# A Mamba block: D x moved to VectorE, a ring of three for C and xc, and one dBx product in four turned by TensorE

### Which function is being tuned?

```python
xc = silu(causal_conv(x_main))                    # 256 channels
ssm = xc @ x_proj_w.T + x_proj_b                  # B (16), C (16), delta (1)
dt = softplus(delta);  A = -exp(A_log)
def step(h, ts):
    dA = exp(A[None] * dt[:, :, None])
    dBx = dt[:, :, None] * B_t[:, None, :] * x_t[:, :, None]
    h = dA * h + dBx
    y = einsum('bdn,bn->bd', h, C_t) + D * x_t
y = (y * silu(z)) @ out_proj_w.T + out_proj_b
```

### What was edited?

D x is no longer a product that starts y on TensorE: VectorE adds `D * xc` to the turned y in PSUM, ahead of the gate, so xc is kept one half longer (a ring of three). The first state's transposes now start y. C_rep holds three groups of four states, where it held four, and the loads are reordered. The fourth state of each group has no diagonal: ScalarE multiplies token-major x by B dt, and TensorE transposes that into dbx_ps. dt goes to DRAM in 16-byte pieces for each partition, where it was 4-byte ones; the tokens then lie in another order in dt_rep, and the exponentials read it at a stride.

```diff
+    SELECTED = GROUP - 1
+    C_RING = 3
+    XC_RING = 3
...
-                if f > 0:
-                    sp.wait_ge(hc_ready, N * (f - 1) + GROUP * (q + 1))
+                turn = GROUPS * f + q
+                at = GROUP * (turn % C_RING)
+                if turn >= C_RING:
+                    sp.wait_ge(hc_ready, GROUP * (turn - C_RING + 1))
...
-                sp.dma_start(dt_dram[f:f + 1, :].rearrange("a (c p) -> p (a c)", p=P), dt_tok[:, :],
-                             allow_slow_non_contiguous=True).then_inc(dt_stored, 16)
+                sp.dma_start(dt_dram[f:f + 1, :].rearrange("a (p c) -> p (a c)", p=P), dt_tok[:, :]).then_inc(dt_stored, 16)
...
-                A.activation(dA[:, j % DA_RING, m, :], dt_rep[:, g % 2, :], ACT.Exp,
+                A.activation(dA[:, j % DA_RING, m, :].rearrange("p (c t) -> p c t", c=CH), dt_rep[:, g % 2, :].rearrange("p (t c) -> p c t", c=CH), ACT.Exp,
                              scale=A_neg[:, m, n:n + 1]).then_inc(dA_ready, 1)
+
+            def dbx_by_token(g, q, c):
+                n = GROUP * q + SELECTED
+                if c == 0:
+                    act.wait_ge(Bdt_ready, g + 1)
+                    if q == 0:
+                        act.wait_ge(x_tok_ready, 2 * (g + 1))
+                    if N * g + n >= GROUP:
+                        act.wait_ge(dbx_placed, 2 * (N * g + n - GROUP + 1))
+                last = A.activation(dbx_tok[:, c, :], x_tok[:, g % 2, c, :], ACT.Copy,
+                                    scale=Bdt_tok[:, g % 2, n, c:c + 1])
+                if c == CH - 1:
+                    last.then_inc(dbx_tok_ready, 1)
...
+                    if g is not None and u % (2 * GROUP) in (1, 2, 3, 4):
+                        dbx_by_token(g, u // (2 * GROUP), u % (2 * GROUP) - 1)
...
+            def skip_x(e, m):
+                if m == 0:
+                    dve.wait_ge(y_turned, e + 1)
+                link(V.scalar_tensor_tensor(y_ps[:, m, :], xc[:, e % XC_RING, m, :], columns[:, 6 + m:7 + m], y_ps[:, m, :],
+                                            ALU.mult, ALU.add))
...
                     if e is not None and u == 7:
+                        skip_x(e, 0)
+                        skip_x(e, 1)
+                    if e is not None and u == 8:
                         gate(e, 0)
                         gate(e, 1)
...
+                if n % GROUP == SELECTED:
+                    pe.wait_ge(dbx_tok_ready, j // GROUP + 1)
                 for c in range(CH):
-                    last = T.matmul(dbx_ps[:, m, c * P:(c + 1) * P], x_tok[:, g % 2, c, m * P:(m + 1) * P],
-                                    sel_B[:, j // GROUP % SEL_RING, n % GROUP * CH + c, :], start=True, stop=True)
+                    if n % GROUP == SELECTED:
+                        last = T.transpose(dbx_ps[:, m, c * P:(c + 1) * P], dbx_tok[:, c, m * P:(m + 1) * P], ident[:, :])
+                    else:
+                        last = T.matmul(dbx_ps[:, m, c * P:(c + 1) * P], x_tok[:, g % 2, c, m * P:(m + 1) * P],
+                                        sel_B[:, j // GROUP % SEL_RING, n % GROUP * CH + c, :], start=True, stop=True)
...
-            def start_y(g, b):
-                if g > 0:
-                    pe.wait_ge(gated, BLKS * (g - 1) + b + 1)
...
-                for c in (2 * b, 2 * b + 1):
-                    for m in range(BLKS):
-                        T.matmul(y_slice(c, m), xc[:, g % 2, m, c * P:(c + 1) * P], D_diag[:, m, :],
-                                 start=(c == 2 * b and m == 0), stop=False, skip_group_check=True)
...
             def sum_states(j, b):
+                g, n = j // N, j % N
+                if n == 0:
+                    if g > 0:
+                        pe.wait_ge(gated, BLKS * g)
...
-                                        is_transpose=True, start=False, stop=(j % N == N - 1), skip_group_check=True)
+                                        is_transpose=True, start=(n == 0 and c == 2 * b and m == 0),
+                                        stop=(n == N - 1), skip_group_check=True)
```

More of the change, by code:

```diff
@@ L102, in mamba_fp4_ffn_kernel @@
         A_neg = sb("A_neg", [P, BLKS, N])
-        D_diag = sb("D_diag", [P, BLKS, P])
         ssm_bias = sb("ssm_bias", [SSM, 1])
@@ L109, in mamba_fp4_ffn_kernel @@
         xT = sb("xT", [P, TAPS - 1 + SEQ])
-        xc = sb("xc", [P, 2, BLKS, HALF])
+        xc = sb("xc", [P, XC_RING, BLKS, HALF])
         gate_z = sb("gate_z", [P, 3, BLKS, HALF])
@@ L121, in mamba_fp4_ffn_kernel @@
         dt_tok = sb("dt_tok", [P, CH])
-        sel_B = sb("sel_B", [P, SEL_RING, GROUP * CH, P])
-        C_rep = sb("C_rep", [P, N, HALF])
+        sel_B = sb("sel_B", [P, SEL_RING, SELECTED * CH, P])
+        dbx_tok = sb("dbx_tok", [P, CH, DI])
+        C_rep = sb("C_rep", [P, C_RING * GROUP, HALF])
         dA = sb("dA", [P, DA_RING, BLKS, HALF])
@@ L191, in mamba_fp4_ffn_kernel @@
         C_stored = sem("C_stored")
-        C_loaded = [sem(f"C_loaded{q}") for q in range(GROUPS)]
+        C_loaded = [sem(f"C_loaded{q}") for q in range(C_RING)]
         stored = sem("stored")
@@ L227, in mamba_fp4_ffn_kernel @@
         sel_ready = sem("sel_ready")
+        dbx_tok_ready = sem("dbx_tok_ready")
         dbx_placed = sem("dbx_placed")
@@ L270, in mamba_fp4_ffn_kernel @@
         SET_CONV_ROWS, SET_CONV_W, SET_COLUMNS, SET_TAPS, SET_BIAS, SET_CONV_W1, SET_TAP_T = 1, 10, 11, 13, 15, 16, 17
-        SET_XPROJ, SET_Z, SET_DVE = 18, 19, 23
+        SET_XPROJ, SET_Z, SET_DVE = 18, 19, 21
         FFW_LINKS = 10 * -(-(FW + FF) // (4 * P))
@@ L311, in load_C, with store_dt @@
                     sp.wait_ge(C_stored, 16 * (f + 1))
-                if f > 0:
-                    sp.wait_ge(hc_ready, N * (f - 1) + GROUP * (q + 1))
-                sp.dma_start(C_rep[:, GROUP * q:GROUP * (q + 1), :].rearrange("p n t -> p (n t)"),
+                turn = GROUPS * f + q
+                at = GROUP * (turn % C_RING)
+                if turn >= C_RING:
+                    sp.wait_ge(hc_ready, GROUP * (turn - C_RING + 1))
+                sp.dma_start(C_rep[:, at:at + GROUP, :].rearrange("p n t -> p (n t)"),
                              C_dram[f:f + 1, GROUP * q * HALF:GROUP * (q + 1) * HALF].partition_broadcast(P))\
-                    .then_inc(C_loaded[q], 16)
+                    .then_inc(C_loaded[turn % C_RING], 16)
+            def store_dt(f):
+                sp.wait_ge(dt_chain, 4 * (f + 1))
+                sp.dma_start(dt_dram[f:f + 1, :].rearrange("a (p c) -> p (a c)", p=P), dt_tok[:, :]).then_inc(dt_stored, 16)
             def spread_dt(f):
-                sp.wait_ge(dt_chain, 4 * (f + 1))
-                sp.dma_start(dt_dram[f:f + 1, :].rearrange("a (c p) -> p (a c)", p=P), dt_tok[:, :],
-                             allow_slow_non_contiguous=True).then_inc(dt_stored, 16)
                 sp.wait_ge(dt_stored, 16 * f)
@@ L363, in _ @@
                 early, f, g, e, e3 = half(s + 1), half(s), half(s - 1), half(s - 2), half(s - 4)
-                if g is not None:
-                    load_C(g, GROUPS - 1)
+                if g is not None and g > 0:
+                    load_C(g, 2)
                 if e3 is not None:
                     store(e3)
+                if g is not None:
+                    load_C(g, 3)
+                if f is not None:
+                    store_C(f)
                 if e is not None and e + 1 < HALVES:
                     load_x_epi(e + 1)
-                if f is not None:
-                    store_C(f)
-                    load_C(f, 0)
                 if early is not None and early + 1 < HALVES:
@@ L376, in _ @@
                 if f is not None:
+                    store_dt(f)
+                    load_C(f, 0)
+                    spread_dt(f)
                     load_C(f, 1)
-                    spread_dt(f)
-                    load_C(f, 2)
             sp.wait_ge(stored, 16 * HALVES)
@@ L431, in select_B @@
                 if turn >= SEL_RING:
[L432 to L435, removed]
+                    pool.wait_ge(dbx_placed, 2 * (GROUP * (turn - SEL_RING) + SELECTED))
+                b = Bdt_tok[:, g % 2, GROUP * q:GROUP * q + SELECTED, :].rearrange("p n c -> p (n c)")
+                G.affine_select(out=sel_B[:, turn % SEL_RING, :, :],
+                                in_=b.unsqueeze(2).broadcast_to([P, SELECTED * CH, P]),
+                                compare_op=ALU.is_equal, fill=0.0, base=0, pattern=[[0, SELECTED * CH], [-1, P]],
                                 channel_multiplier=1).then_inc(sel_ready, 1)
             def times_C(j):
-                g, n = j // N, j % N
-                if n % GROUP == 0:
-                    pool.wait_ge(C_loaded[n // GROUP], 16 * (g + 1))
+                turn = j // GROUP
+                at = GROUP * (turn % C_RING) + j % GROUP
+                if j % GROUP == 0:
+                    pool.wait_ge(C_loaded[turn % C_RING], 16 * (turn // C_RING + 1))
                 if j >= HC_RING:
@@ L446, in times_C @@
```

(44 more changed lines are left out.)

### What did one profiled run look like?

The page is one execution under the profiler, slowest core; times in us unless marked ns, Lnnn a source line. Parts: engine busy times, 40 slices in busy tenths (PEclk is TensorE's granted clock), DMA queues, the critical chain, the costliest instruction groups (busy, mean ns, idle before and its releaser), DMA issues.

```text
span 669.2 us, 10999 instructions
## 1 busy us (share of the span) xinstructions
PE 603.3 (90%) x4270; PEld 502.2 (75%) x4270; DVE 471.4 (70%) x703; ACT 384.5 (57%) x645; POOL 487.1 (73%) x356
## 2 busy tenths in 40 slices
PE   6899999999999999999999999999988898892614
PEld 3468887978798888888797979888888788771403
DVE  3488878677669855996589766985599569936431
ACT  2666465846494749475775758484846382424332
POOL 1266878687769976997689886997699879954322
PEclk9799999999999999999999999999999999997767
DMA  3611311221122211421033202121032100000000
GB/s 91 241 44 67 95 65 64 97 80 64 64 79 82 80 64 31 146 80 64 17 97 104 94 24 82 64 79 64 27 134 80 64 17 17 1 1 16 0 16 16
DMA packets 24530, 43.65 MB, mean 65 GB/s; under 512 B 5554, under 2 KB 19358, under 8 KB 20382
## 3 DMA queue, kind: packets, MB, share of 16 engines
q1 hardware_dynamic: 24478, 42.96, 18.8%
HBM read 40.58 MB, written 2.37 MB: 64 GB/s over the span
## 4 chain that ended last, share of the span: by engine, by line
PE 76%; POOL 9%; DVE 7%; issue 4%; ACT 2%; DMA 0%; SPq 0%; POOLq 0%; ACTq 0%; DVEq 0%
PE dbx_ps L1140 29%; PE y_ps L1163 13%; PE f_ps L1059 7%; PE gr_ps L1212 6%; POOL hc L445 4%; PE f_ps L1242 3%; DVE hs L861 2%; PE y_ps L1156 2%; POOL ff_h L485 2%; PE f_ps L1105 2%; PE gr_ps L1225 2%; PE gr_ps L1193 2%; PE f_ps L1094 1%; PE gr_ps L1180 1%; PE y_ps L1171 1%
## 5 line engine op out<-in xcount | busy, mean ns | idle before, releaser
L445 POOL TENSOR_TENSOR hc<-hs,C_rep 128x1024 f32<-128x1024 f32 x128 | 303.4, 2372 | 93.9 <-DVE hs L861 55.6
L1140 PEld LDWEIGHTS dbx_ps<-sel_B,x_tok 128*128 128x128 f32 x2048 | 255.3, 192 | 62.6 <-issue 35.4
L1140 PE MATMUL dbx_ps<-sel_B,x_tok 128*128 128x128 f32 x2048 | 276.0, 278 | 10.2 <-DVE hs L861 9.8
L861 DVE TENSOR_TENSOR_SCAN hs<-dA,h_last,dbx_ps 128x512 f32<-128x512 f32 x128 | 163.0, 1276 | 64.4 <-PE dbx_ps L1140 61.7
L861 DVE TENSOR_TENSOR_SCAN hs<-dA,dbx_ps 128x512 f32<-128x512 f32 x128 | 155.4, 1216 | 63.2 <-PE dbx_ps L1140 59.7
L611 ACT ACTIVATE dA<-dt_rep,A_neg 128x512 f32<-128x512 f32 x256 | 172.3, 715 | 44.3 <-DVE hs L861 27.6
L1163 PE MATMUL y_ps<-ident,hc 128*128 128x128 f32 x1024 | 146.0, 273 | 0.2 <-POOL hc L445 0.2
L1163 PEld LDWEIGHTS y_ps<-ident,hc 128*128 128x128 f32 x1024 | 118.6, 141 | 2.1 <-issue 1.2
L434 POOL TENSOR_SCALAR_AFFINE_SELECT sel_B<-Bdt_tok 128x2048 f32<-128x2048 f32 x32 | 65.2, 2038 | 0.1
L1059 PE MATMUL f_ps<-xT,conv_wT 128*128 128x512 f32 x112 | 58.4, 608 | 0.0
L651 ACT ACTIVATE ff_q<-gr_ps 128x352 f32<-128x352 f32 x32 | 14.8, 464 | 66.4 <-PE gr_ps L1212 66.1
(11 more groups left out here) (175 smaller groups left out, 666.3 us busy)
## 6 DMA issues: line engine op xcount, KB each, us to landing
C_rep<-C_dram SPq DMA_DIRECT2D x32, 1024.0 KB, 4.6
x_front<-in_L_attn_x_dram SPq DMA_DIRECT2D x8, 256.0 KB, 2.8
x_epi<-in_L_attn_x_dram SPq DMA_DIRECT2D x8, 256.0 KB, 2.9
out_dram<-out_sb SPq DMA_DIRECT2D x8, 256.0 KB, 2.3
dt_rep<-dt_dram SPq DMA_DIRECT2D x7, 256.0 KB, 4.8
hs<-in_L_attn_in_proj_w_dram SPq DMA_DIRECT2D x1, 256.0 KB, 2.8
C_dram<-ssm_rows SPq DMA_DIRECT2D x8, 32.0 KB, 2.6
ff_h<-in_L_ffn_w_down_dram SPq DMA_DIRECT2D x1, 176.0 KB, 2.3
```

Source lines behind the costliest of these rows:

```text
L445: G.tensor_tensor(hc[:, j % HC_RING, :, :], hs[:, j % H_RING, :].rearrange("p (m t) -> p m t", m=BLKS), C_rep[:, n:n + 1, :].broadcast_to( ...
L861: V.tensor_tensor_scan(h, dA[:, j % DA_RING, m, :], dbx_ps[:, m, :], first, ALU.mult, ALU.add)\
L1140: last = T.matmul(dbx_ps[:, m, c * P:(c + 1) * P], x_tok[:, g % 2, c, m * P:(m + 1) * P], sel_B[:, j // GROUP % SEL_RING, n % GROUP * CH + ...
```

### How long did it take before?

| | |
|---|---|
| median of three runs | 673.23 us (671.87 to 676.22) |
| profiled execution | 670.96 us, span 669.2 us |
| TensorE busy | 603.3 us, 90% |
| GpSimd busy | 487.1 us, 73% |
| VectorE busy | 471.4 us, 70% |
| ScalarE busy | 384.5 us, 57% |
| chain that ended last, by engine | PE 76%, POOL 9%, DVE 7%, issue 4%, ACT 2% |
| chain, largest lines | dbx_ps L1140 29%, y_ps L1163 13% |
| exponentials, ScalarE (L611) | 256 of 715 ns, 22 table loads of 1283 ns beside them |

### What was expected?

TensorE was taken to set the pace while states are scanned. From 673 us, 43 saved and 14 added (12 of TensorE's wait, 2 in the tail) gave 644 us, 80% between 627 and 664.

### What happened to the run time?

The edit cost 1.7% of the run time.

The changed kernel takes 684.04 us (median of four runs, 683.83 to 690.51) against 672.79 us for the kernel before: the ratio is 1.0168, with a 95% interval of 1.0109 to 1.0227. It is slower by 1.7%, where I had forecast 644 us. The profiled execution's span is 682.0 us, against 669.2.

A forecast was written before the change was run, and what follows sets the result against it.

The forecast's parts named there:

- 51 of a 60 us step: ScalarE's busy time in a half's step with sixteen small products added, at most 7.4 us a half, to its earlier 44.
- the strongest way to slower: ScalarE's lateness, or exponentials slowed by strided dt, holds TensorE about 2 us at each of 32 groups: 64 us, giving 694.
- a stretch of 66 us: A half's step while states are scanned: TensorE busy 66.0 of 66 us, GpSimd 54, VectorE 48, ScalarE 44.
- The lateness of the turned products: ScalarE finishes them only two slots before TensorE's use; TensorE waits 1.5 us a step, 12 us in all.
- TensorE's saving: Per step, 4.0 us from turned states and 2.1 from D's products: 6.1, 49 over eight halves, about 43 after a partial loss.
- The tail: At the end, the D product now stands between the turned y and the gate: 2 us added.

### Why was the prediction wrong?

- **What was forecast and what came.** I forecast 644 us with a range of 627 to 664; the change took 684.04, slower than the kernel before by 1.7%. The sign was wrong.

- **The step that failed: ScalarE, with the new products, busy for "51 of a 60 us step".** I added the sixteen small products a half that ScalarE now makes for the turned states to its old work and left its exponentials at their old 717 ns, although the change makes them read dt at a stride of four elements. They took 1245 ns. Over 256 exponentials that is 135 us, which the sum did not have; ScalarE is busy for 560.2 us where it was 384.5, and for 70.3 us of a steady step of 75.9, and it has 36% of the chain that ended last, where it had 2%. This is the main cause of the outcome: with everything of the change kept but the stride, taken in one copy for a half in place of 32 exponentials, the kernel took 658.84 us, 1.8% below the kernel before, and the exponentials were back at 716 ns. The new order of dt alone in the kernel before made it slower, 682.1 us against 674.0. I had named the stride as one of two causes in the strongest way to slower, but gave it no price of its own, and slower by over 1% a chance of only 0.08.

- **The step itself was read too short.** I took a stretch of 66 us for a step; a whole step before is 72.6 us, with TensorE busy throughout and ScalarE for 47.7. With the small products at their measured 508 ns, ScalarE would be at 47.7 + 8.1 = 55.8 us and fit; without the stride 55.3 were measured. With 32 exponentials a half at 1245 ns in place of 717, another 16.9, it comes to an estimated 72.7 us (70.3 were measured), about a whole step of the kernel before: next to nothing of what TensorE gave up could then become time.

- **Why a stride costs that.** With four patterns in one kernel, the exponential took 710 ns in order, 769 at 8 bytes between elements, 1230 at 16 and 1241 at 32; a write at 16 bytes took 1245. By the Trainium skill's page "SBUF — State Buffer", section "Specifications (TRN2)", SBUF has lines of 16 bytes, and full bandwidth needs at least two hits in a line. These rows agree: with two elements in a line the price is nearly the old one, with one in a line it is 1.7 times that, and 32 bytes cost no more than 16. No run here has a distance between 8 and 16 bytes, so the 16 is the page's.

- **The lateness of the turned products was real; a step's wait was mis-sized.** I counted 1.5 us of TensorE's wait a step, around each half's second group of states, 12 us in all. With the stride taken out, TensorE waited 2.2 us there in a steady step, and then ran at a mean granted clock of 0.64 for 4.8 us, by an estimate another 1.7 us: 3.9 in all. The mechanism was as I had put it: the group's products stood among two SiLUs, the softplus and their table loads (four, where I had three). What I left out is the clock. It fell behind four of the six waits; behind a wait of the same 2.20 us earlier in the kernel it stayed at 1.00, and why is open. Moving those four products ahead of the thick stretch brought the time from 658.84 to 646.58 us, about the 12 us that I had counted.

- **TensorE's saving was near its size, but not all of it became time.** I had 6.1 us a step, nearly all of it time, and 43 us in all. In the kernel of 646.58 us TensorE's busy time in a steady step fell from 72.6 to 67.5 us, 5.1 less, but the step only from 72.6 to 69.0, and the whole kernel by 25 us (671.24 for the kernel before beside it). The last half shows no gain: from ScalarE's copy of the last y but one out of PSUM (its drain) to that of the last it took 62.9 us before and 62.7 here. So it is luck that 646.58 lies near the forecast 644: my sum held 12 us for a wait that this kernel no longer has.

- **dt's arrival was left out.** I did not price the store of dt at all. In 4-byte pieces it took 9.0 us to land in the kernel before, with 16-byte pieces alone 3.2, and 1.4 in the changed kernel, whose loads are reordered too. With the rest of the change, but the old pieces and no stride, the kernel took 665.08 us (ratio 0.9868), DMA was 13% of the chain and ScalarE waited 23.1 us for dt, against 12.9 before. With the new pieces and one copy it took 658.84 (ratio 0.9816), so the pieces, read through one copy, are worth having; it was the way of reading what they leave behind that cost more.

- **The tail.** I gave 2 us to D x between the turned y and the gate. It took 1.4 us there, yet from ScalarE's drain of the last y to the end it is 68.6 us, where it was 68.9: that term was nothing. In the kernels of 658.84 and 646.58 us the tail is 71.8 us, with TensorE busy for 28.6 us of it in place of 25.4, at a mean granted clock of 0.69 in place of 0.72. D x isn't the cause, since the kernel before with only the new order of dt has the same 71.8; what is stays open.

- **What stays open.** The worth of D x on VectorE and of the rings by themselves: without the turned state, with the old pieces of dt, the kernel took 673.3 us (ratio 0.9975), but ScalarE waited 29.4 us for dt in it, which hides the gain. They weren't run with dt in 16-byte pieces and without the stride.

### What carries over to other kernels?

Where a change alters how an instruction reads or writes, its old row no longer prices it: an access pattern is part of an instruction's shape, though the profile's row shows the same 128x512. Reorder once, in one copy, what many instructions then read. And when work moves from the engine that sets the pace to one with room on average, look for the thickest stretch of that engine's queue and put the work ahead of it, since what waits behind is paid in the gap and, here behind four waits of six, again in the clock.

### What did the runs show of the hardware?

- ScalarE's exponential took 710 ns for 512 elements (f32) in order, 769 when read at a stride of 8 bytes, 1230 and 1241 when read at 16 and 32 bytes, and 1245 when written at 16 bytes: about 1 ns more for each element at 16 bytes or more ((1240 - 710) / 512).
- A gap of 2.2 us in TensorE was followed by 4.8 us at a mean granted clock of 0.64; eight products took 1.65 us where they take 1.04 at 2.4 GHz. Four of the five gaps of that length were followed by such a stretch; behind the other the clock stayed at 1.00.
- A store of 2 KB to DRAM took 9.0 us to land in 4-byte pieces and, in the same kernel, 3.2 us in 16-byte pieces; 1.4 us in the changed kernel, where other loads stand around it.
